# Lower bounds of graph messages as bf16 rows on TensorE, rectified on ScalarE, in the late walks of a four-block GNN kernel

### What is the reference?

```python
for l in range(n_layers):                       # 3 layers
    x = jnp.concatenate([h[src], e], axis=1)
    x = x @ W1[l].T + b1[l]                     # 53125 x 256
    mu = jnp.mean(x, axis=0)
    var = jnp.var(x, axis=0)
    x = (x - mu) * jax.lax.rsqrt(var + BN_EPS) * gamma[l] + beta[l]
    x = jax.nn.relu(x)
    m = x @ W2[l].T + b2[l]
    h = jax.ops.segment_sum(m, dst, num_segments=n_nodes)
    if l < n_layers - 1:
        h = jax.nn.relu(h)
        e = jax.nn.relu(e)
```

### Which lines change?

In the late walks the lower bounds are subtracted on TensorE: each half of a group's PSUM banks first takes a bf16 product of `low_rows` (three rows of -1 at partitions 0, 32 and 64, otherwise zero) with `low_parts`, which holds the bounds in three bf16 parts at those partitions (a part, the remainder's part, and the remainder of that), and the four attribute products accumulate on top of it. After VectorE's add the messages are x - low, so ScalarE's Relu in place takes over from VectorE's maximum; it also sends the signal that the window sum waits for. The shift is formed with `low` added, since the messages are now max(x, low) - low. The first attribute product of a walk is issued after the statistics. The first layer keeps its maximum.

```diff
+        low_parts = sb("low_parts", [D, 2 * D], BF16)
+        low_rows = sb("low_rows", [D, D], BF16)
...
+            def edge2_low(l, i, j):
+                g = i * UNROLL + j
+                pe.wait_ge(S["e_relu"], T["e_relu"] + g + 1)
+                pe.wait_ge(S["pre"], T["pre"] + g - 1)
+                for b in range(2):
+                    pe.matmul(banks[:, 2 * (j % 2) + b, :], low_rows[:, :],
+                              low_parts[:, :].unsqueeze(1).to_broadcast([D, 2, 2 * D]), start=True, stop=False, skip_group_check=True)
+                    for c in (2 * b, 2 * b + 1):
+                        mm = pe.matmul(banks[:, 2 * (j % 2) + b, (c % 2) * 256:(c % 2) * 256 + 256],
+                                       e_ring[:, j % E_SLOTS, c * D:(c + 1) * D], W(f"ee{l}"), start=False, stop=True,
+                                       skip_group_check=True)
+                mm.then_inc(S["ve_mm"], 1)
...
-                edge2(l, 0, 0)
                 pe.wait_ge(S["stat_in"], T["stat_in"] + 2)
...
+                edge2_low(l, 0, 0)
                 with pe.Fori(0, TRIPS - 1) as i:
                     for j in range(UNROLL):
-                        edge2(l, i, j + 1)
+                        edge2_low(l, i, j + 1)
                         scatter2(i, j)
...
+            v.did(dve.memset(low_rows[:, :], 0.0))
+            dve.wait_ge(v.sem, v.n)
+            for p in (0, 32, 64):
+                v.did(dve.memset(low_rows[p:p + 1, :], -1.0))
...
-                v.did(dve.tensor_copy(low[:, :], x_ps[:, 0:2 * D]))
+                if in_parts:
+                    row_of = x_ps[:, 0:2 * D]
+                    dve.wait_ge(v.sem, v.did(dve.tensor_copy(low_parts[:, :], row_of)))
+                    dve.wait_ge(v.sem, v.did(dve.tensor_tensor(low[:, :], row_of, low_parts[:, :], ALU.subtract)))
+                    v.did(dve.tensor_copy(low_parts[32:64, :], low[32:64, :]))
+                    dve.wait_ge(v.sem, v.did(dve.tensor_copy(low_parts[64:D, :], low[64:D, :])))
+                    dve.wait_ge(v.sem, v.did(dve.tensor_tensor(low[64:D, :], low[64:D, :], low_parts[64:D, :], ALU.subtract)))
+                    v.did(dve.tensor_copy(low_parts[64:D, :], low[64:D, :]))
+                else:
+                    v.did(dve.tensor_copy(low[:, :], x_ps[:, 0:2 * D]))
...
+                if in_parts:
+                    dve.wait_ge(v.sem, v.did(dve.tensor_tensor(SH, SH, LOW, ALU.add)))
...
-                        dve.wait_ge(S["pre"], T["pre"] + g + 1)
-                        dve.tensor_tensor(m_again[j], m_again[j], low[:, :].unsqueeze(1).to_broadcast([D, GC, 2 * D]), ALU.max
-                                          ).then_inc(S["msg"], 1)
                         dve_window(dve, T, g, w0, (j + LAG) % 2, 2, merged_ps)
...
                 def hand_on(i, j, more=True):
                     g = i * UNROLL + j
+                    act.wait_ge(S["pre"], T["pre"] + g + 1)
                     if more and j % (UNROLL // 2) == UNROLL // 2 - 1:
-                        act.wait_ge(S["pre"], T["pre"] + g + 1)
                         act.nop(nofuse=True)
                         act_idx(act, j, i + 1)
+                    act.activation(m_again[j], m_again[j], ACT.Relu).then_inc(S["msg"], 1)
                     act_window(act, T, g, (j + 1) % 2, 2)
```

More of the change, by code:

```diff
@@ L1118, in merged_pass @@
                     if j + 1 < UNROLL:
-                        edge2(l, TRIPS - 1, j + 1)
+                        edge2_low(l, TRIPS - 1, j + 1)
                     scatter2(TRIPS - 1, j)
@@ L1672, in finish, with statistics @@
                     dve_window(dve, T, a, dve_window_start(dve, a - LAG), (a + LAG) % 2, 2, turned)
-            def statistics(bet, turned, clear):
+            def statistics(bet, turned, clear, in_parts=False):
                 v.did(dve.memset(acc_ps[:, 1, 0:2 * D], 0.0))
@@ L1752, in merged_pass @@
                 count_tables(T)
-                turned_shift(l, statistics(bet, merged_ps, a1))
+                turned_shift(l, statistics(bet, merged_ps, a1, True))
                 with dve.Fori(0, TRIPS) as i:
```

### Where does the old version spend its time?

The page is one execution under the profiler, slowest core; times in us unless marked ns, Lnnn a source line. Parts: engine busy times, 40 slices in busy tenths (PEclk is TensorE's granted clock), DMA queues, the critical chain, the costliest instruction groups (busy, mean ns, idle before and its releaser), DMA issues. The chain is left out here.

```text
span 3540.2 us, 61132 instructions
## 1 busy us (share of the span) xinstructions
PE 2686.4 (76%) x13905; PEld 1789.3 (51%) x13905; DVE 2046.1 (58%) x3856; ACT 1283.3 (36%) x3147; POOL 2247.8 (63%) x2211
## 2 busy tenths in 40 slices
PE   1688894767767577777779997777779877777998
PEld 0234443555555355655556665555545555554444
DVE  8888594544444467766669845555554555555211
ACT  3776513433332355555557621111112111111211
POOL 1776376777777676666637647777764777776000
PEclk9799997877677899999989999888889888888999
DMA  2333435655553598888838745444434554443200
GB/s 90 102 107 96 163 108 166 194 171 166 163 168 110 173 293 290 295 276 282 279 117 309 272 134 149 142 143 143 141 112 124 148 144 143 139 143 110 117 1 19
DMA packets 305047, 570.21 MB, mean 161 GB/s; under 512 B 54465, under 2 KB 140406, under 8 KB 303510
## 3 DMA queue, kind: packets, MB, share of 16 engines
q1 hardware_dynamic: 204582, 299.39, 28.0%
q0 software_dynamic: 86528, 219.09, 20.8%
q10 hardware_dynamic: 13824, 50.34, 3.5%
HBM read 465.21 MB, written 103.66 MB: 161 GB/s over the span
## 5 line engine op out<-in xcount | busy, mean ns | idle before, releaser
L494 POOL DMA_INDIRECT region<-tab,idx_ring x624 | 649.5, 1041 | 331.0 <-issue 304.6
L1016 PE MATMUL psum<-w_all,region 128*128 128x256 f32 x2496 | 695.7, 429 | 128.0 <-ACT region L2076 94.0
L1016 PEld LDWEIGHTS psum<-w_all,region 128*128 128x128 f32 x2496 | 514.6, 216 | 231.9 <-issue 151.2
L2235 POOL DMA_INDIRECT by_tile<-stage,place x416 | 411.6, 989 | 258.1 <-issue 126.3
L494 POOL DMA_INDIRECT tA<-tab,idx_ring x312 | 331.5, 1063 | 95.1 <-issue 94.8
L571 PE MATMUL psum<-region 128*64 128x256 f32 (+1 forms) x1664 | 236.7, 408 | 201.5 <-DVE region L1765 118.9
L494 POOL DMA_INDIRECT tN<-tab,idx_ring x312 | 314.0, 1006 | 114.8 <-issue 92.9
L578 ACT COPY region<-psum 128x256 f32<-128x256 f32 (+1 forms) x420 | 143.1, 341 | 647.7 <-PE psum L571 647.7
L585 PEld LDWEIGHTS psum<-fold,region 128*128 128x128 f32 x1470 | 227.7, 218 | 161.9 <-issue 161.8
L1027 PE MATMUL psum<-region 128*128 128x256 f32 x1040 | 259.6, 394 | 59.3 <-ACT region L2097 45.8
L585 PE MATMUL psum<-fold,region 128*128 128x64 f32 x1470 | 290.5, 321 | 0.0
(11 more groups left out here) (393 smaller groups left out, 4850.2 us busy)
## 6 DMA issues: line engine op xcount, KB each, us to landing
region<-e_t SPq DMA_DIRECT2D x416, 256.0 KB
region<-by_tile SPq DMA_DIRECT2D x131, 264.0 KB, 2.9
stage<-e_rows SPq DMA_DIRECT2D x208, 132.0 KB
pre_dram<-region ACTq DMA_DIRECT2D x48, 512.0 KB, 4.7
pre_dram<-tN ACTq DMA_DIRECT2D x48, 512.0 KB, 6.3
region<-pre_dram SPq DMA_DIRECT2D x48, 512.0 KB
tN<-pre_dram SPq DMA_DIRECT2D x48, 512.0 KB, 5.0
tA<-dst_row SPq DMA_DIRECT2D x78, 256.0 KB
```

Source lines behind the costliest of these rows:

```text
L494: pool.indirect_dma_start(ring[j][:, c, at:at + width], None, table[:, :], bass.IndirectOffsetOnAxis(ap=idx_at(j, k)[:, c:c + 1], axis=0)) ...
L1016: mm = pe.matmul(banks[:, 2 * (j % 2) + c // 2, (c % 2) * 256:(c % 2) * 256 + 256], e_ring[:, j % E_SLOTS, c * D:(c + 1) * D], W(f"ee{l}") ...
L2235: pool.indirect_dma_start(by_tile[:, :], bass.IndirectOffsetOnAxis(ap=place[:, 2 * q + c:2 * q + c + 1], axis=0), stage[:, k, c, :], None) ...
```

### How fast was the old version?

| | |
|---|---|
| median of 3 executions | 3539.79 us (3536.18 to 3540.2) |
| profiled execution: its own time, span | 3541.47 us, 3540.2 us |
| mean granted TensorE clock | 0.883 |
| busy share: PE, PEld, DVE | 76%, 51%, 58% |
| busy share: ACT, POOL | 36%, 63% |

### What did the forecast say?

The prediction took GpSimd's gathers to bound the late walks: 3540 - 81 (maximum removed) + 10 (starts) = 3469 us, or 3466 us with some of the compare's stalls also gone; range 3440 to 3500 us.

### Faster or slower?

Faster: a run takes 2.2% less time than it did.

| | before | after |
|---|---|---|
| median | 3539.01 us | 3459.83 us (3455.75 to 3466.16, 4 executions) |
| span of the profiled execution | 3540.2 us | 3454.5 us |
| mean granted TensorE clock | 0.883 | 0.919 |

The changed kernel is faster: ratio 0.9778, 95% interval 0.9762 to 0.9794, 79 us by the medians.

The account below looks back on a forecast made before the run.

Parts of the forecast that it names:

- The walk is bounded by the gathers: Late walks: GpSimd's gathers set the pace, 1.37 us each, 5.47 us per group of four; adds wait for gathered rows.
- The maximum's share: Late walks: removing VectorE's maximum, which stretches gathers beginning during it, gives about 81 us.
- all waiting of gathers for VectorE: Late walks: 113 ns per gather above 0.95 us, 0.45 us a group, 94 us over 832 gathers.
- the one-hot compare: VectorE's compare stays, with the maximum's form of operands; keeps perhaps a seventh of the gathers' waiting, 13 us.
- The two added bf16 products: TensorE, each late-walk group: two added products of 512 columns cost at most 0.72 us, bounded by two 128x512 fp8 products.
- TensorE fits under the gathers: Late walks: PE goes from 4.2 to at most 4.9 us a group against 5.0 us of gathers, just fitting.
- the opposite case: Late walks: TensorE, at granted clock 0.84, becomes the limit at about 5.6 us a group, 3575 us; chance of slower 0.07.
- ScalarE's Relu is hidden: Late walks: ScalarE, 18% busy, takes some 1.2 us more a group without costing time.
- The starts of the two walks: Start of each late walk: later first product, bound splitting and delayed index copy cost 5 us each, 10 us.
- 3 us more for the compare: Late walks: some of the one-hot compare's stalls also go, taking the forecast from 3469 to 3466 us.

### Why was the prediction right, and where it was off?

**The cause.** The two late walks are paced by GpSimd's gathers, and VectorE's maximum with the lower bounds lengthened them because both of its operands lay in SBUF. Before the change what the 832 gathers took above an undisturbed 0.947 us adds up to 104 us, 100 us of it in gathers that began inside a maximum; after the change it is 8 us. With the maximum left on VectorE, as wide and as long as ever (1.22 us), but with its bounds read from PSUM, the kernel took 3446.1 us against 3536.1 us of the kernel before in the same comparison. With an unused maximum of two SBUF operands put back into the changed kernel it took 3550.4 us against 3459.8 us. The mean pitch of the gathers in the third layer's walk is 1.385 us before, 1.259 us changed, 1.258 us with the bounds from PSUM and 1.376 us with the unused maximum: the time follows the pitch, and neither TensorE's products, nor ScalarE's Relu, nor VectorE's load sets it. Two SBUF operands are not the only form that does this: a maximum with the constant zero on VectorE, with one operand, also in SBUF, and 0.69 us long, held gathers up as well, for 34 us.

The Trainium skill, SBUF — State Buffer, section Who interferes with whom, says that a VectorE instruction with two SBUF inputs contends with a GpSimd instruction that reads SBUF. By that rule the traces agree: 1.94 us instead of 0.95 us for the gather that began 0.10 us after the unused maximum, 0.95 us for one that began inside the maximum that reads PSUM. That it is the gather's read of its indices from SBUF which waits is an inference; no run here separates it.

**The walk is bounded by the gathers: right.** After the change VectorE still waits for gathered rows (3.32 us ahead of the add shown), and GpSimd issues without a break.

**The maximum's share, forecast at 81 us: 95 us.** From the ninth group on the two walks became 46.6 and 48.5 us shorter. The forecast put all waiting of gathers for VectorE at 94 us, of which the one-hot compare, which has two SBUF operands too, was to keep perhaps a seventh, 13 us. Both terms were mis-sized. All waiting was 104 us: the pitch before was 1.385 us from the ninth group on, where the forecast took 1.37 us from all gathers into one tile, the undisturbed ones at the starts among them. The compare keeps 8 us: 73 gathers wait for it, 0.11 us each, as little is left of its 0.42 us; for the maximum 166 had waited 0.60 us each.

**The two added bf16 products, forecast at most 0.72 us a group: 0.38 us.** While PE catches up at the start of the second layer's walk, at clocks of 0.95 and 0.96 and busy for over 39 us of 40, adds follow each other at 3.76 us (2099.94, 2103.70, 2107.46 us) where they followed at 3.38 us before (2102.76, 2106.15, 2109.53 us). The bound, taken from two 128x512 fp8 products, was nearly twice the measured cost.

**TensorE fits under the gathers: right, and with more room than forecast.** PE was to rise to at most 4.9 us a group; in 2350 to 2450 us it is busy 75.3%, 3.8 us of the 5.04 us that four gathers take. The forecast left out that the granted clock would rise, from 0.84 to 1.00 in this stretch. It also read PE's need from its busy time beside the gathers, 4.2 us a group; where PE alone set the pace it needed 3.38 us before and 3.76 us after. So the opposite case, a walk limited by TensorE at 5.6 us a group, did not come near; no row gave that figure, as the 4.2 us were already taken at a clock of 0.84. The higher clock did not make the gain: with the unused maximum put back and all the products of the change kept, the clock was 0.89 in this stretch and the time was lost in the gathers, which waited for PE in 0.6 us of 200.

**ScalarE's Relu is hidden: right.** It takes 1.06 us a group and ScalarE goes from 18.1% to 37.5% busy. Leaving the rectification on VectorE is not free: with a maximum with zero on VectorE in its place the kernel took 3494.2 us, 34 us more than the changed one.

**The starts of the two walks, forecast at 5 us each: 6.2 and 5.9 us.** GpSimd's idle time ahead of the ninth group went from 12.95 to 19.18 us and from 11.83 to 17.68 us. Most of it is the first group's products, which now stand between the statistics and the first add and run at half speed (1.91 us for four records that take 1.03 us in the walk): 4.13 us of VectorE's idle time end with them. The small VectorE operations that split the bounds are 2.3 us where one copy took 0.4 us.

The forecast, 3466 us, came out 6 us above the measured 3459.8 us. It counted 84 us saved, 81 us and 3 us more for the compare, where the walks became 95 us shorter, and 10 us for the starts, where they cost 12 us. That leaves 3 us unexplained, less than the spread of the runs (3455.75 to 3466.16 us).

### What carries over to other kernels?

Where GpSimd's indirect DMAs pace a loop, read their durations against VectorE's instructions: a gather that lasts until a fixed time after the end of a VectorE instruction, 0.81 to 0.83 us here, was held up by it, however idle VectorE is. In this kernel it removed the wait, without moving any work, to give that instruction one operand in PSUM: it brought 90 us, more than the 79 us of moving it to two other engines. Products that are taken from in front of a serial stretch to behind it come back as latency, here at the low clock, so they cost more there than in the loop.

### What did the runs show of the hardware that was not expected?

- A gather meets VectorE at moments, not over its whole length. Of the kernel before, the 166 gathers that waited for a maximum of two SBUF operands began 0.03 to 1.02 us after its start and took up to 2.01 us. Those that began from 0.95 us ahead of its start to 0.02 us behind it did not wait for it: 21 of these 152 took more than 0.96 us, and they end 0.81 to 0.83 us after the one-hot compare. One whose later part lies in a maximum:

```profile
2500.73 0.95 POOL L494 DMA_INDIRECT tA<-tab,idx_ring  x1 [0.30 <-issue]
...
2501.20 1.22 DVE L1765 TENSOR_TENSOR tA<-tA,low 128x1024 f32<-128x1024 f32 x1
```

- VectorE's maximum with a constant (0.69 us for 128x1024 f32, in SBUF) also holds up a gather that is near its end. With the rectification on VectorE, five gathers began 0.40 to 0.53 us ahead of that operation and still took 1.21 to 1.33 us, to 0.11 to 0.13 us after the operation's end. The other order shows too: where a gather began 0.55 to 0.75 us ahead of the operation, it kept its 0.95 us and the operation took longer, up to 0.91 us. One of each:

```profile
2124.38 1.28 POOL L496 DMA_INDIRECT region<-tab,idx_ring  x1 [0.30 <-issue]
...
2124.86 0.69 DVE L1797 TENSOR_SCALAR tA<-tA 128x1024 f32<-128x1024 f32 x1
...
2717.07 0.95 POOL L496 DMA_INDIRECT region<-tab,idx_ring  x1 [0.30 <-issue]
...
2717.68 0.85 DVE L1797 TENSOR_SCALAR tA<-tA 128x1024 f32<-128x1024 f32 x1
```

  The Trainium skill, SBUF — State Buffer, section Who interferes with whom, also says that tensor_scalar can take both port pairs, and that whoever issues second then blocks fully. The trace agrees that either can be the one that waits, and it has a second moment at which a gather waits, which no maximum with two tensor operands showed. But the price was 34 us; if a gather had waited 0.6 us in each of the 192 groups it would have been 115 us.

- TensorE's granted clock rose to 1.00 in a walk in which PE's busy share did not grow (77.1% before, 75.3% after). The two levels show in the products themselves: 1.03 us for four in the walk, 1.91 us at its start. What PE did differently before is that the sums of a window began after idle times of 0 to 3.2 us between 2440 and 2535 us of the span, and of 0.8 to 1.5 us there after the change; that this is the reason was not tried.
